# Merged key products, sums of squares moved to the feed-forward passes, and a query projection placed ahead of the output product

### What is the reference?

```python
x = _layernorm(x + attn(x))                    # 32 heads of 16, causal
x = _layernorm(x + xattn(x, ctx, ctx))
x = _layernorm(x + ffn(x))                     # silu(x@Wg.T) * (x@Wu.T) @ Wd.T, 1792 hidden

def xattn(q, k, v):                            # (b, 64, 512), 8 heads of 64
    qh, kh, vh = (einsum('bcn,oc->bon', t, W).reshape(b, 8, 64, 512) for t, W in ...)
    qh = softmax(qh, axis=-2) * 64 ** -0.5
    kh = softmax(kh, axis=-1)
    context = einsum('bhdn,bhen->bhde', kh, vh)
    out = einsum('bhde,bhdn->bhen', context, qh).reshape(b, 512, 512)
    out = einsum('bcn,oc->bon', out, Wo) + bo[None, :, None]
    norm = maximum(sqrt(sum(out * out, axis=1, keepdims=True)), 1e-12)
    return out / norm * g * sqrt(64)
```

### Which lines change?

In the cross phase the key products of pieces 0 to 2 become one product of 384 columns, behind the last query projection, and piece 3 follows; `kT` grows to four slots. The first query projection of a pair goes ahead of the output product of the pair before. `sum_squares` leaves the pair loop. The squares of pairs 0 and 1 are summed at the end of the phase; those of pairs 2 and 3 there as well, in a new form; all others inside the feed-forward passes, two passes ahead: GpSimd squares, ScalarE and GpSimd split the squares into a high and a low part, TensorE multiplies both with a matrix of ones per batch, which gives every row of 128 partitions its wide sum, ScalarE takes the root, GpSimd floors it and VectorE inverts it. The down product runs one more step behind, and the layer-norm steps come later in a pass. ScalarE takes some copies in another order.

```diff
                 def iteration(i, first):     # TensorE, cross phase
 ...
                     transpose_k(i, 0)
+                    project_q(i, 0)
                     if not first:
                         output(i - 1)
-                    project_q(i, 0)
                     transpose_k(i, 1)
-                    keys_ctx(i, 0)
                     project_q(i, 1)
                     shift_q(i, 0)
                     transpose_k(i, 2)
-                    keys_ctx(i, 1)
                     project_q(i, 2)
                     shift_q(i, 1)
                     transpose_k(i, 3)
-                    keys_ctx(i, 2)
-                    if not first:
-                        sum_squares(i - 1)
                     project_q(i, 3)
                     shift_q(i, 2)
+                    keys_ctx(i)
                     transpose_q(i, 0)
-                    keys_ctx(i, 3)
 ...
+                    for first_j, end_j in ((0, DC - 1), (DC - 1, DC)):
                         for b in range(2):
+                            pe.wait_ge(tcopy_done[b], 8 * i + end_j + 1)
+                        for n in range(DC):
+                            for b in range(2):
+                                ins = pe.matmul(G[HW * b:HW * b + HW, P * first_j:P * end_j]
+                                                .rearrange("p (j k) -> p j k", k=P),
+                                                ctxT[:, n, b, :], kT[:, first_j:end_j, b, n, :],
+                                                start=(n == 0), stop=(n == DC - 1))
 ...
# ScalarE, cross phase: iteration
                     exp_k(i, 3)
-                    if not first:
-                        copy_y(i - 1)
-                    copy_k(i, 1)
                     if not last:
                         split_ctx(i + 1)
                     exp_q(i, 0)
+                    copy_k(i, 1)
+                    if not first:
+                        copy_y(i - 1)
                     copy_k(i, 2)
                     exp_q(i, 1)
                     copy_k(i, 3)
                     exp_q(i, 2)
+                    if not last:
+                        act.wait_ge(p_done, 16 * i + 16)
+                        split_x(i + 1)
                     copy_q(i, 0)
 ...
# VectorE, feed-forward: new function, and iteration
+                def invert(t, p, quarters):
+                    dve.wait_ge(floor_ready, 2 * t + p + 1)
+                    for n in quarters:
+                        part = inv_wide[:, p, P * n:P * n + P]
+                        ins = dve.reciprocal(part, part)
+                    if DC - 1 in quarters:
+                        ins.then_inc(inv_ready, 1)
 ...
                         gated(t, f)
-                        if not last and f in (1, 3):
-                            add(t + 1, f // 2)
-                        if f == 3:
+                        if not last and f < 4:
+                            invert(t + 1, f // 2, (2 * (f % 2), 2 * (f % 2) + 1))
+                        if not last and f in (4, 5):
+                            add(t + 1, f - 4)
+                        if f == 5:
 ...
# TensorE, feed-forward: new function in place of spread_norms, and iteration
+                def norm_sums(t, p):
+                    pe.wait_ge(sqlo_ready, 2 * t + p + 1)
+                    pe.wait_ge(norm_ready, 2 * t + p - 1)
+                    for r, part in enumerate((sq_hi[:, p, :], sq_lo[p][:, :])):
+                        ins = pe.matmul(norm_bank(p), batch_ones_r[:, :], part, start=(r == 0), stop=(r == 1))
+                    ins.then_inc(sums_done, 1)
 ...
                         gate_up(t, f)
-                        if not last and f in (1, 3):
-                            spread_norms(t + 1, f // 2)
-                        if f >= 2 and f < FC - 1:
-                            down_product(t, f - 2)
+                        if ahead and f in (7, 8):
+                            norm_sums(t + 2, f - 7)
+                        if f >= 3:
+                            down_product(t, f - 3)
```

More of the change, by code:

```diff
@@ L50, in __init__, with sem @@
         self.c_in, self.c_rounded, self.c_ready = (sem(n) for n in ("c_in", "c_rounded", "c_ready"))
+class NormOperands:
+    def __init__(self, nc, c, cross):
+        def sem(name):
+            return c.enter_context(nc.semaphore(name))
+        self.sq, self.sq_hi, self.sq_lo = cross.w_raw, cross.c_split, (cross.w_same[0], cross.w_cross[0])
+        self.inv_wide = c.enter_context(nc.sbuf_tensor("inv_wide", [P, 2, D], F32))
+        self.ones_r = c.enter_context(nc.sbuf_tensor("batch_ones_r", [P, P], F32R))
+        self.ones_ready, self.ones_rounded = sem("f_ones_ready"), sem("f_ones_rounded")
+        self.sq_ready, self.sqhi_ready, self.sqlo_ready, self.sums_done, self.norm_ready, self.floor_ready = (
+            sem(n) for n in ("f_sq_ready", "f_sqhi_ready", "f_sqlo_ready", "f_sums_done", "f_norm_ready",
+                             "f_floor_ready"))
 def low_part(pool, split, raw, half):
@@ L639, in _, with cross_phase @@
                 project(NT - 1, 1)
-def cross_phase(nc, ident, identb, x1, stats, cross, ctx_d, ctxT_d, out_y, sumsq, ffn_weights, ffn_w_in, g_d,
+def cross_phase(nc, ident, identb, x1, stats, cross, ctx_d, ctxT_d, out_y, norm, ffn_weights, ffn_w_in, g_d,
                 g_scaled, xT_hi, xT_lo):
@@ L719, in cross_phase @@
         waited, sp_waited = sem("waited"), sem("sp_waited")
-        y_done, y_ready, sq_ready, sumsq_done, sumsq_ready = (sem(n) for n in (
-            "xy_done", "xy_ready", "sq_ready", "sumsq_done", "sumsq_ready"))
+        y_done, y_ready, sq_ready, sumsq_done = (sem(n) for n in ("xy_done", "xy_ready", "sq_ready", "sumsq_done"))
         with nc.Block() as block:
@@ L790, in iteration @@
                     pool.wait_ge(x_ready, i + 1)
-                    if not first:
-                        squares(i - 1)
+                    if last:
+                        first_squares()
                     if not last:
-                        if not first:
-                            pool.wait_ge(sq_ready, i)
                         split_ctx(i + 1)
@@ L800, in iteration, with first_squares @@
                             divide(i, n, b)
[L802 to L805, removed]
+                def first_squares():
+                    pool.wait_ge(y_ready, 3)
+                    pool.tensor_tensor(square[:, :, :], out_y[:, 0:2, :], out_y[:, 0:2, :], ALU.mult)\
+                        .then_inc(sq_ready, 1)
                 iteration(0, True, False)
@@ L812, in _ @@
                     divide(PAIRS - 1, 3, b)
-                squares(PAIRS - 1)
+                pool.wait_ge(y_ready, 5)
+                for p in range(2):
+                    pool.tensor_tensor(norm.sq[p][:, :], out_y[:, 2 + p, :], out_y[:, 2 + p, :], ALU.mult)\
+                        .then_inc(norm.sq_ready, 1)
+                for p in range(2):
+                    pool.wait_ge(norm.sqhi_ready, p + 3)
+                    pool.tensor_tensor(norm.sq_lo[p][:, :], norm.sq[p][:, :], norm.sq_hi[:, p, :].bitcast(F32),
+                                       ALU.subtract).then_inc(norm.sqlo_ready, 1)
+                for p in range(2):
+                    pool.wait_ge(norm.norm_ready, p + 3)
+                    pool.tensor_scalar(norm.inv_wide[:, p, :], norm.inv_wide[:, p, :], 1e-12, None, ALU.max)\
+                        .then_inc(norm.floor_ready, 1)
             @block.scalar
@@ L903, in _ @@
                 copy_g(PAIRS - 1)
-                act.activation(r_norm[:, :], sumsq[:, 0:2 * 2 * DC], ACT.Sqrt).then_inc(r_norm_ready, 1)
+                act.wait_ge(p_done, 16 * PAIRS)
+                act.wait_ge(r_sums_ready, 1)
+                act.activation(r_norm[:, :], r_sums[:, :], ACT.Sqrt).then_inc(r_norm_ready, 1)
+                copy_q(PAIRS - 1, 3)
+                for p in range(2):
+                    act.wait_ge(norm.sq_ready, p + 3)
+                    act.activation(norm.sq_hi[:, p, :], norm.sq[p][:, :], ACT.Copy).then_inc(norm.sqhi_ready, 1)
+                for p in range(2):
+                    act.wait_ge(norm.sums_done, p + 3)
+                    act.activation(norm.inv_wide[:, p, :], t_bank(p), ACT.Sqrt).then_inc(norm.norm_ready, 1)
                 act.wait_ge(r_moments_ready, 1)
@@ L912, in _ @@
             def _(dve):
-                for s, n in ((exp_done, 4), (tcopy_done[0], 1), (tcopy_done[1], 1), (sumsq_ready, 1)):
+                for s, n in ((exp_done, 4), (tcopy_done[0], 1), (tcopy_done[1], 1), (y_ready, 1), (norm.sq_ready, 2),
+                             (norm.sqhi_ready, 2), (norm.sqlo_ready, 2), (norm.sums_done, 2), (norm.norm_ready, 2),
+                             (norm.floor_ready, 2)):
                     dve.sem_inc(s, n)
@@ L926, in max_q @@
                         top = q_maxv[:, b, :] if n in vector_shifts else q_max[:, b, :]
[L927 to L931, removed]
+                        rows = proj_bank(n, b).rearrange("p (h d) -> p h d", d=HW)
```

(116 more changed lines are left out.)

80 lines of the change are left out of this document (42 added, 38 removed).

### What does the profiler show before the change?

The page is one execution under the profiler, slowest core; times in us unless marked ns, Lnnn a source line. Parts: engine busy times, 40 slices in busy tenths (PEclk is TensorE's granted clock), DMA queues, the critical chain, the costliest instruction groups (busy, mean ns, idle before and its releaser), DMA issues. The chain is left out here.

```text
span 1072.1 us, 24878 instructions
## 1 busy us (share of the span) xinstructions
PE 1027.7 (96%) x8928; PEld 794.4 (74%) x8928; DVE 680.1 (63%) x1369; ACT 553.6 (52%) x1151; POOL 415.8 (39%) x412
## 2 busy tenths in 40 slices
PE   6999999999968799999999999998899999999996
PEld 6888888898747577777777777776677777777774
DVE  4565466546657588888888888889443543544433
ACT  5433443344346477777777777774333434334332
POOL 3423342234244455555555555553222223222221
PEclk9999999999998899999999999999899999999999
DMA  8311211121114512221122211210000000000001
GB/s 250 70 36 40 59 39 39 39 59 33 36 31 137 167 50 57 53 56 49 49 49 49 49 49 49 49 29 1 1 1 21 0 20 20 20 0 20 20 1 40
DMA packets 47679, 49.19 MB, mean 46 GB/s; under 512 B 21793, under 2 KB 31777, under 8 KB 47649
## 3 DMA queue, kind: packets, MB, share of 16 engines
q1 hardware_dynamic: 47648, 48.78, 17.3%
HBM read 31.99 MB, written 4.19 MB: 34 GB/s over the span
## 5 line engine op out<-in xcount | busy, mean ns | idle before, releaser
L780 POOL TENSOR_TENSOR e<-e,q_inv 128x512 f32<-128x512 f32 x128 | 131.0, 1045 | 83.8 <-DVE q_inv L944 81.5
L1326 POOL TENSOR_TENSOR h_lo<-h,h_hi 128x256 f16<-128x256 f32 x112 | 75.1, 671 | 222.4 <-ACT h_hi L1359 221.6
L1447 DVE TENSOR_TENSOR h<-ps_c,gate 128x256 f32<-128x256 f32 x112 | 47.1, 421 | 160.7 <-ACT gate L1355 160.6
L1355 ACT ACTIVATE gate<-ps_c 128x256 f32<-128x256 f32 x112 | 43.0, 384 | 190.7 <-PE ps_c L1520 190.6
L237 POOL TENSOR_TENSOR prob<-prob,neg_max 128x512 f32<-128x512 f32 x64 | 65.5, 1044 | 194.2 <-DVE neg_max L412 194.2
L1134 PEld LDWEIGHTS ps_b<-ident,e 128*128 128x128 f32 x1024 | 120.8, 142 | 21.4 <-POOL e L780 1.7
L1134 PE MATMUL ps_b<-ident,e 128*128 128x128 f32 x1024 | 134.0, 274 | 1.3 <-POOL e L780 1.3
L1520 PE MATMUL ps_c<-x2T_hi,wg 128*128 128x256 f16 x448 | 104.7, 274 | 3.3 <-DVEq L1389 3.3
L1520 PE MATMUL ps_c<-x2T_lo,wg 128*128 128x256 f16 x448 | 104.7, 274 | 0.0
L1520 PE MATMUL ps_c<-x2T_lo,wu 128*128 128x256 f16 x448 | 104.6, 274 | 0.0
L1520 PE MATMUL ps_c<-x2T_hi,wu 128*128 128x256 f16 x448 | 104.6, 274 | 0.0
(11 more groups left out here) (174 smaller groups left out, 2397.3 us busy)
## 6 DMA issues: line engine op xcount, KB each, us to landing
c_raw<-in_ctx SPq DMA_DIRECT2D x32, 256.0 KB, 3.8
x_raw<-y SPq DMA_DIRECT2D x64, 128.0 KB, 2.3
xb<-in_x SPq DMA_DIRECT2D x8, 512.0 KB, 3.6
k_diag<-kT SPq DMA_DIRECT2D x64, 64.0 KB, 2.4
ctxT<-in_ctxT SPq DMA_DIRECT2D x32, 128.0 KB, 2.3
out<-result SPq DMA_DIRECT2D x8, 512.0 KB, 2.8
xT<-in_xT SPq DMA_DIRECT2D x7, 512.0 KB, 3.4
wg<-in_wgT SPq DMA_DIRECT2D x1, 1792.0 KB, 8.5
```

The costliest lines, as they stand in the source:

```text
L780: pool.tensor_tensor(es, es, q_inv[:, n, b, :].unsqueeze(2).broadcast_to([P, XH, HW]), ALU.mult)\
L1326: pool.tensor_tensor(h_lo[:, f, :], h[:, f % 2, :], h_hi[:, f, :], ALU.subtract).then_inc(h_ready, 1)
```

### How fast was the old version?

| what | value |
|---|---|
| median of three runs | 1075.38 us (1072.93 to 1075.71) |
| profiled execution, its own time | 1073.88 us |
| its span | 1072.1 us |
| TensorE busy | 1027.7 us (96%) |
| VectorE, ScalarE, GpSimd busy | 680.1, 553.6, 415.8 us |
| mean granted clock of TensorE | 0.988 |

### What happened to the run time?

Change in run time: -1.8%.

The changed kernel takes 1056.72 us, median of four runs (1055.47 to 1057.01), against 1075.55 us for the kernel before: a ratio of 0.9824, 95% interval 0.9808 to 0.9840, some 19 us less. The profiled execution took 1056.72 us, its span is 1054.9 us.

What follows compares the result with a forecast made beforehand. TensorE was taken to set the pace in the cross-attention phase. 1075.4 us less 19.3 gross gain plus 6 given back is about 1062, shaded to 1061 for VectorE's idle time; range 1053 to 1070 us.

Steps and rivals of the forecast that it cites:

- the pair is set by TensorE's queue alone: Middle of the cross-attention phase: TensorE busy all 40 us of a stretch, so work taken off it shortens each pair.
- The sums of squares taken out of fifteen pairs: Eight narrow products leave every cross-attention pair but the first: fifteen times 0.91 us, 13.7 us gained.
- The merged key products: Three of four key-product groups become one, columns equal: 2.74 us against 3.09, 0.35 us a pair, 5.6 us for sixteen.
- The projection ahead of the output product: Query projection in front of the output product removes no work; it lets VectorE reduce during that product.
- Waits that come back: Transposes without key products and sums between them give copies less time: 0.2 us of wait a pair, 3 us allowed.
- The feed-forward passes: TensorE about even; VectorE's eight reciprocals a pass exceed idle time by 14 us over 28 steps, mostly buffered: 3 us allowed.
- The tail between the phases: Stretch between the cross-attention and feed-forward phases: taken as even within 2 us.

### Why the prediction held, and which of its steps did not

The time was forecast at 1061 us, in a range of 1053 to 1070; it came to 1056.7. Direction and range were right; the gain was put at 14.4 us and came to 18.8. Of the steps behind it, one was wrong in kind: that the pair is set by TensorE's queue alone, so that each piece of work taken off it counts for its own duration and the pieces add up.

**The main cause.** Of the 17.2 us between the two profiled executions, 17.1 fall in the pairs of the cross-attention phase; in the middle of the phase a pair went from 26.00 to 24.68 us. A pair takes the longer of two things: TensorE's own queue, and a ring in which VectorE's reductions and copies and a part of TensorE's queue wait for each other. Before, the queue was the longer one: 26.00 us with no wait of TensorE to be seen, while VectorE waited 2.6 us a pair for the first query projection (total over 13 pairs, times, longest):

```profile
DVE q_maxv L927 <- PE ps_b L1118: 34.1, 13, 2.6
```

The ring was close behind: with the sums alone moved out it shows, at 25.68 us. Moving the sums shortens the queue alone; the projection moved ahead and the key products merged behind it shorten the ring, and only both of them together:

| kernel | TensorE's queue, us | period, us | what sets it |
|---|---|---|---|
| before | 26.00 | 26.00 | queue |
| only the sums moved out | 25.1 (26.00 - 0.91) | 25.68 | ring |
| sums moved, key products merged | about 24.0 | 25.61 | ring |
| the whole change | about 24.0 (24.68 - 0.7 of waits) | 24.68 | ring |
| the whole change, 0.90 us of narrow products added on TensorE | about 24.9 | 25.02 | queue, nearly |
| the whole change, key products in four groups | about 25.1 | 26.12 | ring |

In the old order the ring ran from the first query projection through 15.4 us of VectorE to a copy, and from there over TensorE with the 3.6 us output product back to that projection. The projection in front of the output product takes the product out of this ring. A ring over the second query projection then takes its place; the key products have to leave that one, which merging them behind the last projection does. That is shown by undoing parts: with the key products alone back in their places the kernel took 1080.5 us (ratio to before 1.0037), with the projection alone moved back 1076.3 us (0.9993), with the projection moved back and ScalarE's order made to fit 1067.7 us (0.9913). That the second ring holds the changed kernel at 24.68 us is read from its waits (VectorE 0.9 us a pair for the second query projection, TensorE 0.23 us for VectorE's copy) and from the run with 0.90 us of narrow products added outside the ring, which lengthened the pair by 0.34 us only; no run broke that ring. The parts do not add up: the whole gain is about 19 us, and either of the two parts that shorten the ring, undone alone, costs all of it. For the projection, 8.6 of the 19.6 us lost come from ScalarE's order, which fits the new place only (1076.3 against 1067.7 us); the new place with ScalarE's old order was not tried, but for the rounding of the next context, which left the pair at 24.68 us.

Point by point:

- **The sums of squares taken out of fifteen pairs, put at 13.7 us.** Mis-sized. Moved out alone, the pair fell by 0.33 us and not by 0.91, and the kernel's ratio was 0.9946, about 5.8 us. With work of the same length put back into the changed kernel, the time rose to 1063.0 us, about 6 us.
- **The merged key products, put at 5.6 us by their columns.** The products fell by 0.49 us a pair, more than the 0.35 of the estimate, and transposes with no key product behind them by some 0.6 us in all. But in the old order merging brought 0.07 us a pair (25.68 to 25.61), and in the new one it is worth 1.44 us (26.12 to 24.68). By the ring's account 1.2 of the 1.44 us are the place that the first group left, ahead of the second query projection, and not the columns; four groups in the new place were not tried.
- **The projection ahead of the output product, put at nothing, with a remark that VectorE could reduce meanwhile.** The remark was the point: with ScalarE's fitting order it is worth 25.61 - 24.68 = 0.93 us a pair, and 11.0 us of the whole kernel (1067.7 against 1056.7), the largest step when it is taken last.
- **Waits that come back, put at 0.2 us a pair.** About 0.7 us.
- **The feed-forward passes, put at +3 us for reciprocals in VectorE's idle time.** They cost nothing. The passes with sums are as long as before, 38.36 us from transposes to transposes against 38.38, and TensorE has no wait on VectorE in them, though VectorE's idle time ahead of a gated step fell from 1.43 to 63.1/85 = 0.74 us. Its groups in six passes of the changed kernel:

```profile
L1482 DVE RECIPROCAL inv_wide<-inv_wide 128x128 f32<-128x128 f32 x48 | 42.1, 918 | 0.0
L1539 DVE TENSOR_TENSOR h<-ps_c,gate 128x256 f32<-128x256 f32 x85 | 34.2, 403 | 63.1 <-ACT gate L1434 63.1
```

  The phase is even 1.24 us shorter: its first pass is 0.83 us longer, the one before the last, which has no sums to form, 0.97 us shorter, and the last 0.98 us shorter, where a wait of 0.66 us for the low part of a gated product is gone.
- **The tail between the phases, put at even within 2 us.** It grew by 0.9 us.
- **Not foreseen: one stall of 9.5 us in the second pair, 5.6 before.** ScalarE's rounding of the next context now stands ahead of the copies of the key transposes, and waits there for a transfer that was issued behind 5.4 MB of feed-forward weights. Moved behind those copies it gave 1053.5 us, with the stall at 6.3 us and the period unchanged. The Trainium skill, page "DMA: Bandwidth & Descriptors", section "Queues, rings and completion order", says that each DMA engine consumes the descriptors of a ring in order, and that a later one may still finish its write before an earlier one. The trace is in keeping with both: the first half of the context, issued behind the weights at 341.42, lands after 17.4 us, 1.3 us before the last weight (issued at 340.47, 19.7 us); the second half, which SyncE could issue only at 351.9, lands behind it, just ahead of the rounding at 361.64. Over the whole kernel such a transfer takes 3.8 us in the median.

So the sum came out near the time because its errors offset each other: too much for the sums, nothing for the move, too little for the waits, too much for the feed-forward. That the total came within 5 us of the forecast (1061 against 1056.7) is luck in this sense; the direction is not.

### What carries over to other kernels?

An engine that is busy all the time may have a ring just behind it: before adding up work taken off it, follow the second busiest engine's longest wait once round (who lets it go, and what stands on the first engine's queue between) and put the ring's length into the sum as a floor. Work taken off such a ring once it sets the pace counts in full or nearly so, work taken off beside it only until the ring is reached; so reorder the ring first, on every engine that feeds it, and undo single parts with the other engines' order made to fit, or the test measures the misfit.

### What did the runs show of the hardware?

- A VectorE instruction took more than twice its time while GpSimd worked. The normalisation of the next rows takes 0.50 us before (median 498 ns) and 1.22 us in the changed kernel, where GpSimd's split of the context now overlaps it; the timelines of VectorE and GpSimd there:

```profile
610.60 1.22 DVE L998 TENSOR_SCALAR y<-y,ln_scale,ln_shift  x1
```

```profile
609.16 2.37 POOL L73 TENSOR_TENSOR c_split<-c_raw,c_split 64x1024 fp32r<-64x1024 f32 x1 [3.43 <-ACT c_split L852]
```

  It ends 0.29 us after the split does (611.82 and 611.53). The Trainium skill, page "SBUF — State Buffer", section "Who interferes with whom", says that some VectorE instructions, a tensor_scalar among them, can take a pair of ports shared with GpSimd, that whoever issues first holds it for the whole instruction, and that the other is blocked meanwhile. The trace agrees: this tensor_scalar ends behind the split, while the maxima of a bank in PSUM, which ran beside the same split at 609.17, took 0.68 us, no longer than the 0.69 us of before. Here it cost nothing: with the rounding of the context moved later, the instruction was back at 0.50 us and the period still 24.68 us.
- Eight transposes of 128x128 in float32 take 0.79 us to the next start when a projection follows (0.85 us where they themselves stand behind a float32 product), and 0.96 us when a float32 product follows (key products, the mix, the output product). Why was not tried.
